# Half-size Hadamard transforms: sums and differences on the other engines, soft threshold split over three

**Profiler page.** How to read it: one execution, slowest core, us unless ns; L and a number is a source line. 1 busy time by engine, 2 the same in 40 slices (tenths; PEclk the granted TensorE clock), 3 DMA queues, 4 the chain that set the end, 5 groups by cost and what they waited for, 6 DMA issues and landing times.

```text
span 1149.3 us, 18480 instructions; the slowest of 8 cores (1136.6 to 1149.3 us)
## 1 busy us (share of the span) xinstructions
PE 983.3 (86%) x7876; PEld 846.9 (74%) x7876; DVE 601.3 (52%) x778; ACT 573.8 (50%) x699; POOL 197.0 (17%) x82
## 2 busy tenths in 40 slices
PE   3778803569969979999999999997997999999997
PEld 1333303456549979999999996556996999999997
DVE  0211111325545546676767687444564667676767
ACT  0212201227657635556666565557653556665654
POOL 0000111000000003223232343000001322323231
PEclk9999957779987877889999999998786889999999
DMA  8999999859969931333343457995981233334334
GB/s 227 293 273 269 235 203 198 174 119 205 207 139 233 246 107 58 127 110 135 126 139 124 136 158 185 209 206 141 238 225 36 94 128 116 138 124 135 127 132 147
DMA packets 87809, 190.28 MB, mean 166 GB/s; under 512 B 11152, under 2 KB 14640, under 8 KB 85680
## 3 DMA queue, kind: packets, MB, share of 16 engines
q1 hardware_dynamic: 77376, 170.87, 54.3%
q0 software_dynamic: 4224, 16.78, 7.4%
q10 hardware_dynamic: 6128, 1.45, 0.7%
HBM read 120.64 MB, written 68.44 MB: 165 GB/s over the span
## 4 chain that ended last, share of the span: by engine, by line
PE 55%; DMA 12%; ACT 5%; DVE 5%; issue 1%; SPq 1%; ACTq 0%; DVEq 0%
PE psum L711 19%; PE psum L745 10%; PE psum L729 10%; DMA normed<-image 6%; PE psum L718 6%; PE psum L661 6%; DMA over<-x 4%; ACT image L757 3%; PE psum L632 3%; PE psum L699 2%; DMA sign<-x 1%; ACT image L805 1%; DVE along_w L960 1%; ACT along_w L825 1%; DVE resid L987 1%
## 5 line engine op out<-in xcount | busy, mean ns | idle before, releaser
L863 POOL TENSOR_TENSOR over<-over,thr 128x1024 f32<-128x1024 f32 x62 | 164.9, 2660 | 730.9 <-ACT over L821 730.9
L711 PEld LDWEIGHTS psum<-wht_full,image 128*128 128x128 f32 x1024 | 231.5, 311 | 7.8 <-issue 4.6
L711 PE MATMUL psum<-wht_full,image 128*128 128x128 f32 x1024 | 229.2, 382 | 4.2 <-DVE image L944 4.2
L960 DVE TENSOR_TENSOR along_w<-psum,along_w 128x1024 fp32r<-128x1024 f32 x64 | 78.4, 1224 | 171.0 <-ACT along_w L825 171.0
L699 PE MATMUL psum<-mix,image 128*128 128x128 f32 x1024 | 144.2, 316 | 11.7 <-DVE image L944 6.6
L699 PEld LDWEIGHTS psum<-mix,image 128*128 128x128 f32 x1024 | 142.7, 230 | 12.9 <-DVE image L944 7.7
L745 PE MATMUL psum<-wht,along_h 128*128 128x256 f32 x1024 | 144.6, 296 | 7.0 <-DVE along_h L1000 7.0
L745 PEld LDWEIGHTS psum<-wht,along_h 128*128 128x128 f32 x1024 | 133.9, 205 | 8.4 <-DVE resid L987 6.7
L729 PE MATMUL psum<-wht,freq 128*128 128x256 f32 x1024 | 137.0, 289 | 0.0
L729 PEld LDWEIGHTS psum<-wht,freq 128*128 128x128 f32 x1024 | 131.3, 198 | 0.5 <-issue 0.4
L825 ACT ACTIVATE along_w<-psum 128x1024 fp32r<-128x1024 f32 x64 | 65.7, 1027 | 130.3 <-PE psum L711 130.3
(11 more groups left out here) (70 smaller groups left out, 1022.5 us busy)
## 6 DMA issues: line engine op xcount, KB each, us to landing
image<-x SPq DMA_DIRECT2D x16, 2048.0 KB, 28.1
resid<-normed SPq DMA_DIRECT2D x63, 512.0 KB, 3.7
y<-resid SPq DMA_DIRECT2D x63, 512.0 KB, 2.8
normed<-image SPq DMA_DIRECT2D x24, 1024.0 KB, 10.4
xin<-x SPq DMA_DIRECT2D x80, 256.0 KB, 7.3
image<-w_re POOLq DMA_DIRECT2D x4, 2048.0 KB, 21.0
image<-w_im POOLq DMA_DIRECT2D x4, 2048.0 KB, 22.5
over<-x SPq DMA_DIRECT2D x32, 256.0 KB, 7.4
```

Source lines behind the costliest of these rows:

```text
L711: mm = pe.matmul(psum[:, bank + o, at:at + P], mixed[:, 2 * t + f, 2 * i + o, :], k["wht_full"][:, 0, 0:P], start=True, stop=True)
L863: pool.tensor_tensor(both, both, k["thr"][:, :].unsqueeze(1).broadcast_to([P, 2, 2 * W]), ALU.subtract).then_inc(over_made, 1)
L960: dve.tensor_tensor(along_w[:, 1, :], psum_of("fwd_w"), along_w[:, 0, :].bitcast(FP32), ALU.subtract).then_inc(copied[slot], 1)
```

**Timings so far.**

- time of the kernel, median of 3 runs: 1147.47 us (1140.44 to 1157.46)
- span of the profiled execution, slowest core: 1149.3 us
- spans of the eight cores: 1136.6 to 1149.3 us
- busy: PE, PEld, DVE, ACT, POOL: 983.3, 846.9, 601.3, 573.8, 197.0 us
- chain that ended last: PE: 55% of the span
- of it L711 `fwd_w`, L745 `inv_w`, L729 `inv_h`, L718 `fwd_h`: 19%, 10%, 10%, 6%
- one step in 560 to 640 us (start of `fwd_w` to the next): about 8.1 us
- mean of one, ACT on 128x1024 out of PSUM (L821, L825, L827), of SBUF (L813): 1.02, 1.03, 1.02 us; 1.05 us
- mean of one, ACT on 128x512 out of PSUM (L847): 0.60 us
- mean of one, DVE 128x1024 with a PSUM operand (L960), 128x512 (L1000): 1.22, 0.68 us
- POOL 128x1024 subtraction (L863), 24 in the steady stretch: 2.49 to 2.77 us, median 2.76

**Computes.**

```python
# layer 0 (Fourier layer, 1x1 convolution, gelu, group norm) gives x, (16, 64, 256, 256), float32
f = fwht(fwht(x, axis=-1), axis=-2)                # Walsh-Hadamard, 256 long, both axes
Wq = quaternion_weight(w_r, w_i, w_j, w_k)         # 64 x 64
f = einsum('oc,bchw->bohw', Wq, f)
f = sign(f) * maximum(abs(f) - T, 0.0)             # T is (256, 256)
y = ifwht(ifwht(f, axis=-1), axis=-2) + x          # ifwht is fwht / 256
```

**Change tried.** Every transform is now a product with the 128x128 Hadamard matrix in float32, and what joins the two halves of an axis is a sum and a difference made by another engine. `inv_h` and `inv_w` have 8 matmuls of 128 columns each in place of 16 of 256; there is no more split into high and low but for `fwd_h`. ScalarE copies the stationary operand of the next `fwd_w` into a contiguous buffer (`gathered`), takes sign and absolute value (in place in PSUM), takes the maximum with zero in SBUF, and copies half of `inv_h`'s result. VectorE subtracts the threshold out of PSUM and makes the sum and the difference behind `inv_h`. GpSimd multiplies by the sign and makes the sum and the difference ahead of `inv_h`.

```diff
-        freq = sb("freq", [P, 2, UNIT], FP32R)
-        along_h = sb("along_h", [P, 2, UNIT], FP32R)
-        over = sb("over", [P, 2, UNIT])
+        gathered = sb("gathered", [P, 2, 2 * 2, P])
         sign = sb("sign", [P, 2, UNIT], BF16)
+        soft = sb("soft", [P, 2, 2, 2, W])
+        freq = sb("freq", [P, 2, 2, 2, W])
+        first_t = sb("first_t", [P, 2, H])
+        along_h = sb("along_h", [P, 2, 2, H])
         resid = sb("resid", [P, 2, UNIT])
...
+        def halves_of(kind):
+            return psum_of(kind).rearrange("p (o t h) -> p o t h", o=2, t=2)
+        def butterfly_f(engine, b, i):
+            engine.wait_ge(soft_made, b * STEPS + i + 1)
+            if b * STEPS + i >= 2:
+                engine.wait_ge(*(in_psum(b, "inv_h", i - 2) if i >= 2 else in_psum(b - 1, "inv_h", STEPS - 2 + i)))
+            part = soft[:, i % 2]
+            for s, op in enumerate((ALU.add, ALU.subtract)):
+                engine.tensor_tensor(freq[:, i % 2, s], part[:, :, 0], part[:, :, 1], op).then_inc(freq_made, 1)
...
+                        else:
+                            pe.wait_ge(step_gathered, b * (STEPS - 1) + i)
                         for o in range(2):
                             for f in range(2):
                                 for t in range(2):
                                     at = W * f + P * t
-                                    mm = pe.matmul(psum[:, bank + o, at:at + P], mixed[:, 2 * t + f, 2 * i + o, :],
-                                                   k["wht_full"][:, 0, 0:P], start=True, stop=True)
+                                    rows_of = mixed[:, 2 * t + f, o, :] if i == 0 else gathered[:, o, 2 * t + f, :]
+                                    mm = pe.matmul(psum[:, bank + o, at:at + P], rows_of, k["wht_full"][:, :],
+                                                   start=True, stop=True)
...
                     elif kind == "fwd_h":
                         pe.wait_ge(*in_sbuf(b, "fwd_w", i))
                         for o in range(2):
                             for part in range(2):
-                                mm = pe.matmul(psum[:, bank + o, :], k["wht"][:, 0, 0:P],
+                                mm = pe.matmul(psum[:, bank + o, :], k["wht"][:, :],
                                                along_w[:, part, 512 * o:512 * o + 512],
                                                start=(part == 0), stop=(part == 1))
                     elif kind == "inv_h":
-                        pe.wait_ge(soft_split, b * STEPS + i + 1)
+                        pe.wait_ge(freq_made, 2 * (b * STEPS + i) + 2)
                         for o in range(2):
                             for t in range(2):
-                                for f in range(2):
-                                    for part in range(2):
-                                        at = 512 * o + W * f + P * t
-                                        mm = pe.matmul(psum[:, bank + o, H * t:H * t + H],
-                                                       freq[:, part, at:at + P], k["wht"][:, f, :],
-                                                       start=(f + part == 0), stop=(f + part == 2))
-                            if o == 0:
-                                mm.then_inc(first_inv_h, 1)
+                                for s in range(2):
+                                    mm = pe.matmul(psum[:, bank + o, H * t + P * s:H * t + P * s + P],
+                                                   freq[:, i % 2, s, o, P * t:P * t + P], k["wht_full"][:, :],
+                                                   start=True, stop=True)
                     elif kind == "inv_w":
+                        pe.wait_ge(*in_sbuf(b, "inv_h", i))
                         for o in range(2):
-                            if o == 0:
-                                pe.wait_ge(first_along_h, b * STEPS + i + 1)
-                            else:
-                                pe.wait_ge(*in_sbuf(b, "inv_h", i))
                             for r in range(2):
-                                for t in range(2):
-                                    for part in range(2):
-                                        at = 512 * o + H * t
-                                        mm = pe.matmul(psum[:, bank + o, W * r:W * r + W],
-                                                       along_h[:, part, at + r:at + H:2], k["wht"][:, t, :],
-                                                       start=(t + part == 0), stop=(t + part == 2))
+                                for s in range(2):
+                                    mm = pe.matmul(psum[:, bank + o, W * r + P * s:W * r + P * s + P],
+                                                   along_h[:, s, o, r::2], k["wht_full"][:, :],
+                                                   start=True, stop=True)
                             if o == 0 and is_last(b, i):
...
                 for step in range(STEPS + 3):
-                    if 2 <= step <= STEPS + 1:
-                        i = step - 2
-                        act.wait_ge(soft_made, b * STEPS + i + 1)
-                        act.activation(freq[:, 0, :], over[:, i % 2, :], ACT.Copy).then_inc(soft_high, 1)
                     if 1 <= step <= STEPS:
                         i = step - 1
                         act.wait_ge(*in_psum(b, "fwd_h", i))
                         if i >= 2:
-                            act.wait_ge(soft_split, b * STEPS + i - 1)
-                        act.activation(over[:, i % 2, :], psum_of("fwd_h"), ACT.Abs).then_inc(abs_made, 1)
+                            act.wait_ge(soft_made, b * STEPS + i - 1)
+                        act.activation(sign[:, i % 2, :], psum_of("fwd_h"), ACT.Sign)
+                        act.activation(psum_of("fwd_h"), psum_of("fwd_h"), ACT.Abs).then_inc(abs_made, 1)
                     if step < STEPS:
                         act.wait_ge(*in_psum(b, "fwd_w", step))
                         act.activation(along_w[:, 0, :], psum_of("fwd_w"), ACT.Copy).then_inc(along_w_high, 1)
                     if 1 <= step <= STEPS:
-                        act.activation(sign[:, (step - 1) % 2, :], psum_of("fwd_h"), ACT.Sign
-                                       ).then_inc(copied[SLOT_OF["fwd_h"]], 1)
+                        part = soft[:, (step - 1) % 2].rearrange("p o f w -> p (o f w)")
+                        act.wait_ge(*in_sbuf(b, "fwd_h", step - 1))
+                        act.activation(part, part, ACT.Relu).then_inc(relu_made, 1)
...
+                    if step < STEPS:
+                        if step + 1 < STEPS:
+                            act.activation(gathered.rearrange("p o m r -> p m o r"),
+                                           mixed[:, :, 2 * step + 2:2 * step + 4, :], ACT.Copy
+                                           ).then_inc(step_gathered, 1)
...
                     if 2 <= step <= STEPS + 1:
                         i = step - 2
-                        for o in range(2):
-                            if o == 0:
-                                act.wait_ge(first_inv_h, b * STEPS + i + 1)
-                            else:
-                                act.wait_ge(*in_psum(b, "inv_h", i))
-                            one = slice(2 * W * o, 2 * W * o + 2 * W)
-                            act.activation(along_h[:, 0, one], psum_of("inv_h")[:, one], ACT.Copy
-                                           ).then_inc(along_h_high, 1)
+                        act.wait_ge(*in_psum(b, "inv_h", i))
+                        if i >= 1:
+                            act.wait_ge(*in_sbuf(b, "inv_h", i - 1))
+                        act.activation(first_t[:, :, :], halves_of("inv_h")[:, :, 0], ACT.Copy).then_inc(first_t_made, 1)
...
         def _(pool):
             for b in range(batch):
-                for step in range(STEPS + 2):
-                    if 1 <= step <= STEPS:
-                        i = step - 1
-                        pool.wait_ge(abs_made, b * STEPS + i + 1)
-                        if i < STEPS - 1:
-                            both = over[:, i % 2, :].rearrange("p (o q) -> p o q", o=2)
-                            pool.tensor_tensor(both, both, k["thr"][:, :].unsqueeze(1).broadcast_to([P, 2, 2 * W]),
-                                               ALU.subtract).then_inc(over_made, 1)
-                        else:
-                            second = over[:, i % 2, 2 * W:]
-                            pool.tensor_tensor(second, second, k["thr"][:, :], ALU.subtract).then_inc(over_made, 1)
+                for i in range(STEPS):
+                    pool.wait_ge(relu_made, b * STEPS + i + 1)
+                    part = soft[:, i % 2].rearrange("p o f w -> p (o f w)")
+                    pool.tensor_tensor(part, part, sign[:, i % 2, :], ALU.mult).then_inc(soft_made, 1)
+                    butterfly_f(pool, b, i)
...
                 for step in range(STEPS + 3):
-                    if 2 <= step <= STEPS + 1:
```

(61 more changed lines are left out.)

**Effect.** Run time went down by 8.2%.

The changed kernel takes 1063.26 us, median of 4 runs (1052.53 to 1072.36), beside 1147.33 us of the kernel before (1140.44 to 1157.46). The ratio is 0.918 (95% interval 0.910 to 0.926): faster by 8.2%. In two of the four runs one die was disturbed, and the ratio leaves them out; the profiled execution is an undisturbed one, with a span of 1050.7 us (cores 1039.8 to 1050.7).

What follows compares the result with a forecast made beforehand. TensorE bound the old steps; afterwards a 12 us path less 4.5 us (full clock) or TensorE (clock 0.81) gives about 7.55 us. Saving 0.7 us over 64 steps, 45 us, less 6 for fill and drain, gave 1108 us (1075 to 1150).

Steps and rivals of the forecast that it cites:

- main cause: In the steps, fwd_w's strided load falls: a record takes 225 ns, against 130 ns from contiguous rows in the mix stage.
- about 6.2 us a step at full clock: TensorE's work in a step: three units of 16 contiguous-price records with fwd_h, 7.6 us at clock 0.81.
- a longer path takes over ... so a step is about 7.5 us: In the steps at full clock, fwd_h through ScalarE, VectorE and GpSimd takes 12 us and sets the step.
- 4.5 us off the path: Allowance in the steps: TensorE's order allows the path one step plus fwd_h, fwd_w and inv_w, 4.5 us.
- 6 for fill and drain: Filling and draining the longer path twice gives back 6 us of the gain.
- ScalarE's 5.8 us ... fit.: In the steps, ScalarE's 5.8 us and VectorE's 5.0 us of work fit within a step of about 7.5 us.
- Either clock gives about 7.55 us.: A step takes about 7.55 us at full clock or at 0.81, in place of 8.1 to 8.4 us.
- a forecast of 7.6: TensorE's three units with fwd_h take 7.6 us a step at clock 0.81.
- The strongest way to the other side: GpSimd's half-size operations in the steps take 2.7 us each: path 14.1, step 9.5, kernel about 1230 us; slower had chance 0.12.

**Why the prediction was wrong.**

The prediction was 1108 us, between 1075 and 1150; the kernel took 1063.26 (before: 1147.33), below the range. Direction and main cause were right; the step that turned them into a size was not.

**The main cause, forecast rightly.** The gain comes from `fwd_w` reading its stationary operand out of a contiguous copy. Its 16 weight loads fell from 3.60 to 1.86 us, and the round (the time from one step to the next) from 8.16 to 6.62 us. With the copy taken out and all the rest of the change left in, the kernel took 1150.55 us, ratio 0.999 to the kernel before (0.994 to 1.004). With the copy put alone into the kernel before, made by ScalarE, it took 1093.10 us, ratio 0.953 (0.948 to 0.958).

The forecast took the price from the mix stage (130 ns a load at clock 0.81) and said that TensorE would need about 6.2 us a step at full clock. In a run that made the copy in the first step of each image only, so that TensorE never waited for it, the round was 6.38 us. Two misses partly cancelled in that 6.2: at full clock three units of 16 loads come to about 5.1 us (48 x 130 ns x 0.81) and `fwd_h` to 1.1; measured, the loads of the three units take 5.58 us from start to start and those of `fwd_h` 0.80. The Trainium skill ("SBUF — State Buffer", section "Door 1: The DMA port swizzle (why `[64,N]` ≈ `[32,N]`)") says that each access that crosses to a new line of 16 bytes pays a penalty, so that float32 can be read with a stride of up to 4 elements for free. The traces agree with it: at 1,024 bytes a load takes 225 ns and ScalarE's copy 2.05 us where others take 1.05, while `inv_w`, at 8 bytes, takes 1.96 us for 16 loads and contiguous ones take 1.86 to 1.98.

**The step that failed: "a longer path takes over ... so a step is about 7.5 us".** The forecast said that at full clock the way from the start of `fwd_h` over ScalarE, VectorE and GpSimd to the start of its `inv_h` takes 12 us and so sets the step, not TensorE. It did not: in the timeline after, the way took 10.5 us (from 565.56 - 6.62 = 558.94 to 566.94 + 2.50 = 569.44), TensorE came to that `inv_h` only 11.5 us after the start of `fwd_h` (563.77 + 6.62 = 570.39), and the round was 6.62 us. Two things were wrong in the step.

First the rule for turning a path into a round. The path from the start of `fwd_h` to the start of its own `inv_h` crosses TensorE's queue in this order: three units, a wait, the `inv_h` of the round before, three units, a wait. The wait ahead of `inv_h` is in it twice. The forecast took 4.5 us off the path to get the round, as if only the round stretched and not also the second wait. In truth path = 2 x round - `inv_h` (1.8 us from its start to the next `fwd_h`), so round = (path + 1.8) / 2, where the path sets the round at all. With the forecast's own 12 us that is 6.9 us, a gain of 1.2 us in 64 steps, 77 us less its 6 for fill and drain: 1076 us, nearer to the 1063.26 but still above it. A run of the changed kernel with two more GpSimd additions of 128x512 in each step (2.6 us) tests the rule. The path should then be 10.5 + 2.6 = 13.1 us and the round (13.1 + 1.8) / 2 = 7.45. Measured: 13.06 us, rounds of 7.53 and 7.31 us in turn, 7.42 on average, TensorE waiting 0.7 to 0.9 us for GpSimd in these, and 1111.66 us for the kernel (one run). My expectation of that run took the three units (4.9 us as measured) off only once, gave 8.1 us and so repeated the mistake.

Second the lengths. The path took 10.5 us, not 12: GpSimd's product 2.15 us where 2.76 were put in, its sum and difference 2.50 for both where 3.34 were put in. So it had about 1 us to spare and set nothing. This error alone decides: with 10.5 us even the forecast's way gives 6.0 us, below its 6.2 for TensorE. The prices from the kernel before held more than GpSimd's work. Two overlaps in its trace show this (L950 makes the low part for `inv_h` on VectorE, L863 subtracts the threshold on GpSimd; the subtraction beside the second L950 starts at 567.06 and takes 2.76 us):

```profile
439.21 1.23 DVE L950 TENSOR_TENSOR freq<-over,freq 128x1024 fp32r<-128x1024 f32 x1
440.17 2.50 POOL L863 TENSOR_TENSOR over<-over,thr 128x1024 f32<-128x1024 f32 x1 [5.43 <-ACT over L821]
...
566.37 1.21 DVE L950 TENSOR_TENSOR freq<-over,freq 128x1024 fp32r<-128x1024 f32 x1
```

VectorE's L950 has both its inputs in SBUF. Beside the first, it ran on for 0.27 us after GpSimd's subtraction had begun, and the subtraction took 2.50 us. Beside the second the overlap is 0.52 us (566.37 + 1.21 - 567.06), and the subtraction took 2.76 us. Take off the overlap and both are about 2.24 us. The 1.67 us of the half-size one likewise had 0.52 us of VectorE's work in it. In the change every VectorE operation of a step reads at least one operand from PSUM, and GpSimd's 64 products lie between 2.12 and 2.16 us, its 128 half-size operations between 1.26 and 1.29. The Trainium skill ("SBUF — State Buffer", section "Who interferes with whom") says that a VectorE instruction with two SBUF inputs and a GpSimd instruction that reads SBUF lock each other out: whichever came first keeps the other waiting. The traces agree, in both directions. In the kernel before with only the copy added, on ScalarE, there is a round in which GpSimd began 0.17 us ahead and VectorE took 3.31 us in place of 1.22, and one in which VectorE began 0.02 us ahead and GpSimd took 3.49 us.

**"ScalarE's 5.8 us ... fit."** Mis-sized: 5.8 us leaves room for the copy at the 1.05 us of an ordinary operation, and it took 2.05. ScalarE has about 6.3 us of work a round and waits 0.35 us for VectorE; that sets the round at 6.62 us. Without the copy in each step the round was 6.38, so this costs 0.24 us a step.

**"Either clock gives about 7.55 us."** For the clock of 0.81 that was near: on a core held there, in the run with the copy in the first step only, the round was 7.45 us, beside a forecast of 7.6. But the profiled execution of the change had the full clock in its steps, where the kernel before had 0.81 in part of them. Some 10 us of the 99 between the two traces are that.

**"The strongest way to the other side"** (GpSimd at 2.7 us for each half-size operation) did not come about. The measured price was 1.27 us.

**What the rest of the change is worth.** Without the copy, nothing in the kernel's time (ratio 0.999) and 0.15 us a round in the trace; with it, what lies between the ratios 0.953 and 0.918. In the old arrangement, with ScalarE making the copy, the round averaged 7.2 us: GpSimd and VectorE still met, and in one round of four TensorE waited 1.66 us for it. That is 0.4 of the 0.6 us between 7.2 and 6.62. Two rounds of the four took 6.53 us with TensorE's loads end to end, so the traces show no gain from the rest of the change on an undisturbed round (6.62 us in the change). What it brings seems to be the disturbances that it removes; how the locks and ScalarE's load share them was argued, not shown.

**What to carry to other kernels.**

When a wait sits in a software pipeline ahead of a unit, count how often the long path passes through it before you turn the path's excess into time per round; here it passed twice, so a round stretches by half of the excess. Look for matmuls whose stationary operand is read with a large stride: one contiguous copy by another engine cut 16 loads from 3.60 to 1.86 us, but the copy reads with the stride too and took 2.05 us in place of 1.05, enough to make that engine the limit. A duration taken from a busy trace may hold another engine's work: check what overlapped it, above all on GpSimd beside VectorE operations that have both inputs in SBUF.

**What the runs showed of the hardware that was not expected.**

**The copy alone, put on GpSimd in the kernel before, made that kernel 1.7% longer** (1167.05 us, ratio 1.011 to 1.022) although it did to TensorE what it was to do (`fwd_w`'s loads took 1.99 us). The loss went through three engines: GpSimd held VectorE (3.29 us in place of 1.22), VectorE was late for TensorE, and TensorE waited 1.64 us a round.

**A hold of the clock.** On some cores the records show a granted clock of 0.81 instead of 1.00 for about 160 us at a time, from the mix stage on into the steps. Windows of the run with the copy in the first step only, cores 0 and 2, 100 us of the steps (stretch, us, busy of each engine with its records, PEclk, DMA share, GB/s):

```profile
core 0: us, PE busy (x) PEld busy (x) DVE busy (x) ACT busy (x) POOL busy (x), PEclk, DMA share, GB/s
430.00:530.00 100.00, 99.67 (x690) 97.17 (x690) 64.27 (x66) 63.14 (x69) 62.75 (x41) 0.80 0.38 124
...
core 2: us, PE busy (x) PEld busy (x) DVE busy (x) ACT busy (x) POOL busy (x), PEclk, DMA share, GB/s
430.00:530.00 100.00, 99.50 (x808) 96.47 (x808) 74.09 (x78) 71.08 (x80) 73.10 (x47) 1.00 0.46 153
```

Core 0 stays at 0.80 and gets 690 matmul records done, core 2 at 1.00 gets 808. Its first image's steps take 249 us, core 2's 232. In the profiled execution before, 12 of the 16 pairs of core and image had such a hold; after, none; the other runs had 4 (the change without the copy), 2 (the copy by GpSimd), 2 (copy in the first step) and 0 (the other two). A hold came to two neighbouring cores together (0 and 1, 2 and 3, and so on). It cost the kernel before only about 5 us an image (288 against 283, 279 against 274), and about 17 us in the run above. The loads show why: held, 16 strided ones of `fwd_w` took 3.63 us against 3.60, and 16 contiguous ones 2.35 against 1.99; the round went from 8.16 to 8.75 us in the one kernel and from 6.39 to 7.45 in the other. Whether the change makes the hold rarer was not shown: kernels with nearly the same steps differ in it.
